# Mixture of experts behind attention: slot results scattered in token order instead of stored and gathered

### What is the reference?

```python
logits = x @ w_router
top_logits, top_idx = jax.lax.top_k(logits, TOPK)          # 2 of 8 experts per token
scores = jax.nn.softmax(top_logits, axis=-1)
...
for e in range(E):
    m = (eid == e).astype(x.dtype)[:, None]
    h1 = permuted * m @ fc1_w[e]
    proj, gate = jnp.split(h1, 2, axis=-1)
    out_perm = out_perm + jax.nn.silu(proj) * gate @ fc2_w[e]
unperm = jnp.zeros_like(out_perm).at[sorted_idx].set(out_perm)
moe_out = (unperm.reshape(-1, TOPK, orig_shape[-1]) * scores[:, :, None]).sum(axis=1)
shared = silu(hidden_states @ gate_w) * (hidden_states @ up_w) @ down_w
x = x + tanh(g_ffn[0]) * (moe_out + shared)
```

### Which lines change?

Each row scattered into slot_x now carries two more numbers: twice its token number, and the expert of its first choice. VectorE computes from them, once a slot's rows have been loaded, each row's place in token order: twice the token number, plus one if the slot's expert is not the first choice; padding rows go to a spill area behind. The store of each slot's result becomes one indirect scatter, issued by GpSimd, into token_y, where the two rows of a token lie side by side. Behind the slots four plain loads of 1 MB take the place of the 32 gathers; they wait for all slot results. Three shared batches run ahead of the slots and one behind, the shared result of the last batch is added after all tiles have been combined, and the output is stored from X in eight transfers of 256 KB instead of sixteen of 128 KB. VectorE's part of the slot loop is unrolled.

```diff
-    slot_x = nc.dram_tensor("slot_x", (ROWS, D), F32, kind="Internal").ap()
-    slot_y = nc.dram_tensor("slot_y", (SLOTS * P, D), F32, kind="Internal").ap()
+    DT = D + 2
+    slot_x = nc.dram_tensor("slot_x", (ROWS, DT), F32, kind="Internal").ap()
+    token_y = nc.dram_tensor("token_y", (2 * T + SLOTS * P, D), F32, kind="Internal").ap()
...
         X = sb("X", [P, NT, D])
-        CH = sb("CH", [P, NT, D])
-        ZERO = sb("ZERO", [P, D])
+        CH = sb("CH", [P, NT, DT])
+        ZERO = sb("ZERO", [P, DT])
...
 
-        XG = R4[:, 0:768].rearrange("p (s d) -> p s d", s=UN)
+        XG = R4[:, 3072:3072 + UN * DT].rearrange("p (s d) -> p s d", s=UN)
...
-        NGA = 8
-        GA = R3[:, 0:2 * NGA * D].rearrange("p (s k d) -> p s k d", s=NGA, k=2)
-        FO = R3[:, 4096:4096 + NGA * D].rearrange("p (s d) -> p s d", s=NGA)
+        GA = R3[:, :].rearrange("p (t k d) -> p t k d", t=NT, k=2)
 
...
         M2_AT = 2 * TB + 2
-        BE = B - 2
-        COMBINED = ((0, 1, 2, 2), (2, 2, 2, 0))
+        BE = B - 1
+        COMBINED = (0, 2, 3, 0)
...
+                    sp.wait_ge(dest_ready, j + 1)
                     sp.dma_start(XG[:, u, :], slot_x[rows_at(load_row[u], ROWS - P), :]).then_inc(xg_in[u], 16)
-                if not (first and u < 2):
-                    store_result(j - 2, (u - 2) % UN)
-
-            def store_result(j, u):
-                sp.wait_ge(y_ready, j + 1)
-                sp.dma_start(slot_y[bass.ds(j * P, P), :], YE[:, u, :]).then_inc(y_out[u], 16)
 
             over_slots(sp, slot_dmas)
-            for j in (SLOTS - 2, SLOTS - 1):
-                store_result(j, j % UN)
-
-            for t in range(NT):
-                b, q = divmod(t, TB)
-                sp.wait_ge(fo_ready, t + 1)
-                sp.dma_start(out[b, q * P:(q + 1) * P, :], FO[:, t % NGA, :]).then_inc(fo_out[t % NGA], 16)
-            for n in range(NGA):
-                sp.wait_ge(fo_out[n], 16 * (NT // NGA))
+
+            for u in range(UN):
+                sp.wait_ge(y_out[u], 16 * (SLOTS // UN))
+            for b in range(B):
+                sp.dma_start(GA[:, b * TB:(b + 1) * TB, :, :].rearrange("p t k d -> p t (k d)"),
+                             token_y[2 * b * S:2 * (b + 1) * S, :].rearrange("(t p k) d -> p t (k d)", p=P, k=2))\
+                  .then_inc(ga_in[b], 16)
+            for n in range(NT // 2):
+                b, h = divmod(n, 2)
+                if b < BE:
+                    sp.wait_ge(tile_ready, 2 * n + 2)
+                else:
+                    sp.wait_ge(base_ready, n + 1)
+                sp.dma_start(out[b, 2 * h * P:2 * (h + 1) * P, :].rearrange("(t p) d -> p t d", p=P),
+                             X[:, 2 * n:2 * n + 2, :]).then_inc(out_done, 16)
+            sp.wait_ge(out_done, 16 * (NT // 2))
...
-            nc.gpsimd.memset(ZERO[:, :], 0.0).then_inc(zero_ready, 1)
+            nc.gpsimd.memset(ZERO[:, 0:D], 0.0).then_inc(zero_ready, 1)
+            nc.gpsimd.memset(ZERO[:, D:D + 1], 16.0 * T).then_inc(zero_ready, 1)
+            nc.gpsimd.memset(ZERO[:, D + 1:DT], -1.0).then_inc(zero_ready, 1)
+            nc.gpsimd.iota(spill[:, :], [[P, SLOTS]], base=2 * T, channel_multiplier=1,
+                           allow_small_or_imprecise_dtypes=True).then_inc(tokens_in, 1)
+            nc.gpsimd.iota(CH[:, :, D], [[2 * P, NT]], base=0, channel_multiplier=2,
...
 
-            pool.wait_ge(pos_y_ready, 1)
-            for u in range(UN):
-                pool.wait_ge(y_out[u], 16 * (SLOTS // UN))
-            for t in range(NT):
-                for k in range(2):
-                    if t >= NGA:
-                        pool.wait_ge(fo_ready, t - NGA + 1)
-                    nc.gpsimd.indirect_dma_start(GA[:, t % NGA, k, :], None, slot_y,
-                                                 bass.IndirectOffsetOnAxis(ap=pos_y[:, t, k:k + 1], axis=0))\
-                        .then_inc(ga_in[2 * (t % NGA) + k], 16)
+            for j in range(SLOTS):
+                pool.wait_ge(dest_ready, j + 1)
+                pool.wait_ge(y_ready, j + 1)
+                nc.gpsimd.indirect_dma_start(token_y, bass.IndirectOffsetOnAxis(ap=dest[:, j:j + 1], axis=0),
+                                             YE[:, j % UN, :], None).then_inc(y_out[j % UN], 16)
 
...
                 step(nc.vector.tensor_copy(ixf[:, sl, :], ix8[:, sl, 0:2]))
+                step(nc.vector.tensor_copy(CH[:, sl, D + 1], ixf[:, sl, 0]))
...
-                                              tl[0:1, 3, :].unsqueeze(1).to_broadcast([1, SLOTS, E]), ALU.is_ge)])
-                many([nc.vector.tensor_tensor(ge[:, 1, :, :], ge[:, 0, :, :],
+                      nc.vector.tensor_tensor(ge[:, 0, :, :], io40[:, :].unsqueeze(2).to_broadcast([P, SLOTS, E]),
+                                              tl[:, 3, :].unsqueeze(1).to_broadcast([P, SLOTS, E]), ALU.is_ge)])
+                many([nc.vector.tensor_tensor(ge[0:1, 1, :, :], ge[0:1, 0, :, :],
...
                                               hop[:, :].unsqueeze(1).to_broadcast([1, SLOTS, E]), ALU.mult),
                       nc.vector.tensor_reduce(eidf[:, :], ge[:, 0, :, :], AX.X, ALU.add)])
-                step(nc.vector.tensor_reduce(rowf[:, :], ge[:, 1, :, :], AX.X, ALU.add))
+                step(nc.vector.tensor_reduce(rowf[:, :], ge[0:1, 1, :, :], AX.X, ALU.add))
                 nc.vector.scalar_tensor_tensor(out=row[:, :], in0=io40[0:1, :], scalar=float(P), in1=rowf[:, :],
                                                op0=ALU.mult, op1=ALU.add).then_inc(table_ready, 1)
-                nc.vector.tensor_scalar(eid[:, :], eidf[:, :], float(E - 1), None, ALU.min).then_inc(table_ready, 1)
-
-            def place_results():
-                step(nc.vector.tensor_tensor(shift[:, 0, :], tl[:, 3, :], tl[:, 0, :], ALU.subtract))
-                step(nc.vector.scalar_tensor_tensor(out=shift[:, 1, :], in0=shift[:, 0, :], scalar=float(P), in1=ecap[:, :],
-                                                    op0=ALU.mult, op1=ALU.subtract))
-                step(nc.vector.tensor_tensor(PM[:, :, :, :].rearrange("p t k e -> p (t k) e"), OH[:, :, :, :].rearrange("p t k e -> p (t k) e"),
-                                             shift[:, 1, :].unsqueeze(1).to_broadcast([P, 2 * NT, E]), ALU.mult))
-                step(nc.vector.tensor_reduce(back[:, :, :], PM[:, :, :, :], AX.X, ALU.add))
-                nc.vector.tensor_tensor(pos_y[:, :, :], posf[:, :, :], back[:, :, :], ALU.add).then_inc(pos_y_ready, 1)
+                nc.vector.tensor_scalar(eid[:, :], eidf[0:1, :], float(E - 1), None, ALU.min).then_inc(table_ready, 1)
 
             dve.wait_ge(consts, 9)
...
             hidden(1, 0)
-            place_results()
             for h in range(2):
...
 
-            def slot_products(it, u, first, last):
-                j = it * UN + u
+            def destination(j):
+                u = j % UN
+                dve.wait_ge(xg_in[u], 16 * (j // UN + 1))
+                nc.vector.scalar_tensor_tensor(out=destf[:, j:j + 1], in0=XG[:, u, D + 1:DT], scalar=eidf[:, j:j + 1],
+                                               in1=XG[:, u, D:D + 1], op0=ALU.not_equal, op1=ALU.add).then_inc(token_of, 1)
+                dve.wait_ge(token_of, j + 1)
+                nc.vector.tensor_tensor(dest[:, j:j + 1], destf[:, j:j + 1], spill[:, j:j + 1], ALU.min).then_inc(dest_ready, 1)
+
+            dve.wait_ge(tokens_in, 2)
+            destination(0)
+            for j in range(SLOTS):
+                it, u = divmod(j, UN)
                 dve.wait_ge(se_ready, j + 1)
                 wait(dve, he_t, j - UN + 1)
                 nc.vector.tensor_tensor(HE[:, u, :], SE[:, u, :], PS[:, 1 + u, IE:I2], ALU.mult).then_inc(he_ready, 1)
+                if j + 1 < SLOTS:
+                    destination(j + 1)
                 if u == UN - 1:
                     slot_result(it, 0)
-                elif not first:
+                elif it:
                     slot_result(it - 1, u + 1)
-
-            over_slots(dve, slot_products)
             for u in (1, 2):
                 slot_result(PASSES - 1, u)
 
             def combine(t):
-
-                n = t % NGA
-                dve.wait_ge(ga_in[2 * n], 16 * (t // NGA + 1))
-                dve.wait_ge(ga_in[2 * n + 1], 16 * (t // NGA + 1))
-                dve.wait_ge(base_ready, 2 * (t // TB + 1))
-                nc.vector.scalar_tensor_tensor(out=X[:, t, :], in0=GA[:, n, 0, :], scalar=scg[:, 0, t:t + 1],
-                                               in1=X[:, t, :], op0=ALU.mult, op1=ALU.add).then_inc(fo1, 1)
-                dve.wait_ge(fo1, t + 1)
-                if t >= NGA:
-                    dve.wait_ge(fo_out[n], 16 * (t // NGA))
-                nc.vector.scalar_tensor_tensor(out=FO[:, n, :], in0=GA[:, n, 1, :], scalar=scg[:, 1, t:t + 1],
-                                               in1=X[:, t, :], op0=ALU.mult, op1=ALU.add).then_inc(fo_ready, 1)
-
-
-            done = iter(range(NT))
```

(82 more changed lines are left out.)

### What did one profiled run look like?

How to read it: one execution, slowest core, us unless ns; L and a number is a source line. 1 busy time by engine, 2 the same in 40 slices (tenths; PEclk the granted TensorE clock), 3 DMA queues, 4 the chain that set the end, 5 groups by cost and what they waited for, 6 DMA issues and landing times.

```text
span 535.0 us, 7777 instructions
## 1 busy us (share of the span) xinstructions
PE 494.8 (92%) x2230; PEld 246.6 (46%) x2231; DVE 314.9 (59%) x722; ACT 224.5 (42%) x476; POOL 84.8 (16%) x95
## 2 busy tenths in 40 slices
PE   3999879999999999999987979988999999999884
PEld 2555312333333232333256745655666666664643
DVE  2754598898999888888268854522322222233264
ACT  1544307777777777777821110023323232331010
POOL 5160000000000000000000357710000000005772
PEclk9999968999999999999999798999999999999998
DMA  8576521489994222210000013421222222213553
GB/s 250 170 206 200 165 87 55 138 215 192 196 193 136 60 62 76 74 30 2 1 2 0 25 55 108 168 69 40 89 87 87 81 89 88 88 61 99 144 155 104
DMA packets 52336, 55.48 MB, mean 104 GB/s; under 512 B 8400, under 2 KB 46672, under 8 KB 52304
## 3 DMA queue, kind: packets, MB, share of 16 engines
q1 hardware_dynamic: 46768, 44.33, 29.2%
q0 software_dynamic: 3072, 8.39, 5.1%
q10 hardware_dynamic: 2464, 2.36, 1.5%
HBM read 35.27 MB, written 19.66 MB: 103 GB/s over the span
## 4 chain that ended last, share of the span: by engine, by line
PE 85%; DVE 7%; issue 3%; POOL 2%; DMA 1%; ACT 1%; SPq 0%; DVEq 0%
PE PS L1281 13%; PE PS L1057 12%; PE PS L976 12%; PE PS L1112 11%; PE PS L1175 9%; PE PS L1270 6%; PE PS L1187 5%; PE PS L1027 5%; PE PS L1004 3%; PE PS L1067 2%; PE PS L1262 2%; PE PS L1255 2%; POOL slot_x L416 1%; DMA w_v<-in_WvT_dram 1%; PE PS L1090 1%
## 5 line engine op out<-in xcount | busy, mean ns | idle before, releaser
L614 DVE TENSOR_REDUCE nmax<-PS 128x1 f32<-128x512 f32 x256 | 161.9, 682 | 13.0 <-PE PS L976 12.3
L516 ACT ACTIVATE R<-PS 128x512 f32<-128x512 f32 x256 | 132.6, 602 | 37.0 <-PE PS L1112 37.0
L976 PE MATMUL PS<-R 96*128 96x512 bf16 x256 | 101.2, 399 | 3.4 <-DVE nmax L614 2.2
L1112 PE MATMUL PS<-R 98*128 98x512 bf16 x256 | 87.3, 384 | 1.1 <-ACT R L516 1.0
L1281 PE MATMUL PS<-R 128*128 x156 | 73.6, 594 | 1.5 <-ACT R L574 1.0
L1057 PE MATMUL PS<-R 128*32 128x512 f32 x512 | 68.2, 605 | 0.0
L909 DVE TENSOR_TENSOR R<-R,PS 128x256 f32<-128x256 f32 x39 | 16.4, 422 | 69.0 <-ACT R L571 43.5
L433 POOL DMA_INDIRECT R<-slot_y,pos_y x32 | 31.5, 984 | 145.7 <-DMA slot_y<-R 136.3
L976 PEld LDWEIGHTS PS<-R 96*128 96x128 bf16 x256 | 25.2, 99 | 61.5 <-DVE nmax L614 46.3
L571 ACT ACTIVATE R<-PS 128x256 f32<-128x256 f32 x39 | 15.0, 384 | 80.3 <-PE PS L1281 80.3
L410 POOL TENSOR_TENSOR rstd<-var_eps,minus_half 128x4 f32<-128x4 f32 x4 | 4.1, 1015 | 255.2 <-DVE var_eps L597 255.2
(11 more groups left out here) (130 smaller groups left out, 510.1 us busy)
## 6 DMA issues: line engine op xcount, KB each, us to landing
R<-q_parts SPq DMA_DIRECT2D x96, 64.0 KB, 2.8
R<-k_parts SPq DMA_DIRECT2D x96, 64.0 KB, 2.8
R<-slot_x SPq DMA_DIRECT2D x39, 128.0 KB, 2.0
slot_y<-R SPq DMA_DIRECT2D x39, 128.0 KB, 1.7
R<-in_fc_w_dram SPq DMA_DIRECT2D x8, 512.0 KB, 4.1
k_parts<-R SPq DMA_DIRECT2D x8, 384.0 KB, 2.6
q_parts<-R SPq DMA_DIRECT2D x8, 384.0 KB, 2.5
fc<-in_fc_w_dram SPq DMA_DIRECT2D x8, 256.0 KB, 4.9
```

The lines of the kernel that those rows point to most:

```text
L516: nc.scalar.activation(PT[:, kt, j, :], PS[:, (G * (TB * i + kt) + j) % 3, :], ACT.Exp).then_inc(exp_done, 1)
L614: nc.vector.tensor_reduce(nmax[:, i % 2, j * TB + qt:j * TB + qt + 1], PS[:, smax_bank(n), :], AX.X, ALU.max, negate=True).then_inc(max_re ...
L976: mm(PS[:, smax_bank(n), :], QS[g][0:KS, j, qt * P:(qt + 1) * P], KST[g][0:KS, j, :], start=True, stop=True).then_inc(smax_done, 1)
L1112: mm(PS[:, n % 3, :], KST[g][0:KM, j, kt * P:(kt + 1) * P], QS[g][0:KM, j, :], start=True, stop=True).then_inc(st_done, 1)
```

### How fast was the old version?

| what | value |
|---|---|
| time, median of three runs (lowest to highest) | 537.86 us (537.29 to 537.91) |
| time of the profiled execution | 536.76 us |
| its span in the profile | 535.0 us |
| mean granted TensorE clock | 0.97 |
| busy share of the span: PE, DVE, ACT, POOL | 92%, 59%, 42%, 16% |
| chain of work that ended last: share on PE | 85% |
| slot loop on TensorE | 362.1 to 482.8 us, 3.02 us per slot |
| gathers on GpSimd, 32 issues | 485.8 to 526.8 us |

### What happened to the run time?

Change in run time: +0.71%.

The changed kernel takes 541.34 us (median, 539.31 to 543.12) beside 537.29 us of the kernel before: 1.0071 times its time, 95% interval 1.0054 to 1.0088. It became slower by 4 us, where 2 us less were forecast. Its profiled execution took 542.25 us.

A forecast was written before the change was run, and what follows sets the result against it. TensorE was taken as the bound: slots end near 503.7, TensorE near 526, loads and VectorE combinations reach 530.6, and the store ends near 533.2, 2 us under 535.0. Predicted 535.2 us, from 531.5 to 540.

The forecast's parts named there:

- The slots end near 503.7: End of the slot loop: 482.8 us before, one shared batch of 22.3 us moved ahead, its 1.46 us gap gone.
- the sum: Timeline up to the slots' end: the earlier 482.8 us plus the moved 22.3 us batch, less its 1.46 us gap.
- the 1.46 us gap: Before the moved shared batch's down product: 1.46 us should vanish, that product standing inside the next batch's gate and up products.
- the small operations of the slot loop: Slot loop: two small VectorE operations per slot should hide; one GpSimd scatter per 3.02 us slot fits a 2.4 us landing.
- The tail: Behind the slots: scatter, four loads arriving 513 to 524, sixteen VectorE combinations, additions to 530.6, last store ending near 533.2.
- The first load: Behind the slots: last result landed by about 507, first 1 MB load arriving at 513, at 3.7 us per MB.
- The feared case: Four loads behind the slots at half rate beside stores: last lands near 537, time about 547, milder 540; slower 0.23.

### Why was the prediction wrong?

The forecast was 535.2 us, about 2 us faster; the kernel takes 541.34 us, 4 us slower. The main cause: the change slowed the part ahead of the slots, which the forecast took as untouched, by 5.7 us in the pair of traces, while the new second half is worth nothing (194.9 us beside 195.1). Two side effects of the carried numbers, shifted buffers and a longer routing chain, make the loss, and part of it shows as a lower granted clock of TensorE. With 96 unused bytes that put the work areas back on multiples of 256 bytes, and with the carried numbers kept off the routing chain, the same kernel takes 0.9995 (0.9979 to 1.0012) of the time before.

- **"The slots end near 503.7": wrong, 510.6.** This step carried the miss of 6.9 us, in two terms. One is the front (attention and routing), which the sum carried over from the kernel before: 5.5 us of the miss. Cutting the traces at the first down product of the shared expert, 195.1 us lay behind it before and 194.9 after, so the loss lay ahead of it. The other is the 1.46 us gap that was to vanish because the down product would stand inside the next batch's gate and up products. The gap only moved: TensorE waited 1.44 us inside that batch, at 374.8 us. VectorE adds the shared result of one batch to X before it takes up the next batch's first product, so it stands still until the down product ends (373.4 us), and TensorE, two gate and up products ahead by then, has to wait for it.
- **Shifted addresses, left out of the sum.** Two more numbers per row moved four large buffers by 160 bytes per partition. The share of time of the transfers on the main queue rose from 29.2% to 31.0% though they moved fewer bytes (43.47 instead of 44.33 MB), and the attention operands landed in 3.2 us instead of 2.8. TensorE waited 0.4 to 1.6 us in attention for the transfer of the row maxima in the four profiles with shifted areas, and at most 0.3 us in the four without; attention took 180.1 to 181.7 us in the former and 179.3 to 180.0 in the latter, all at full clock. Realigning alone brought the ratio from 1.0071 to 1.0026. Shifting the kernel before alone gave only 1.0014 (0.9992 to 1.0036), so the size is known as 0.1 to 0.45%, no closer. The Trainium skill, "DMA: Bandwidth & Descriptors", section "How a descriptor splits into AXI transactions", says of reads that a descriptor which does not start on a multiple of 256 bytes also fetches the unused bytes ahead of its start, and that these cost beats. For the stores, which read from the shifted areas, the traces agree in direction: the 384 KB stores of the keys landed in 2.6 us in the kernel before and in 3.0 in its shifted copy. The loads, which write to these areas, landed in 2.8 and 3.2 us (keys); of writes that section says nothing. Whether 64 bytes would be enough was not tried.
- **The carry on the routing chain, left out too.** The forecast counted the small operations of the slot loop, which did hide (3.02 us per slot before and after), and not those of the routing, where nothing hides. There a copy of 0.21 us per batch stands ahead of the placing, and a wait in front of each scatter. From the placing of the first batch to the last rstd (the reciprocal deviation of the second layer norm, on which the last batch waits) it took 10.6 us before, 11.6 to 11.7 in four profiles with the carry and 12.05 in a fifth. No copy stands in this stretch: GpSimd started 0.92 to 0.95 us behind the placing instead of 0.31, and its first issue took 1.7 us instead of 1.25; of the changed code only the wait stands there. Why a wait that has long been met costs this much is not shown. The remaining 0.4 us of the fifth profile is one issue of 1.37 us instead of 0.96; such an issue also occurs without the carry (1.47 us in the kernel before, shifted, with 11.1 us for the stretch). TensorE's wait for the last batch's rows rose from 1.4 us to 2.3 to 2.4, and fell to 1.3 with copies and wait out of the chain. The carried columns alone, in the kernel before, cost 1.0035 (1.0020 to 1.0050); moving copies and wait out of the chain took the realigned kernel from 1.0026 to 0.9995. What each of the two costs by itself was not measured.
- **The granted clock, taken as unchanged.** TensorE's clock stands at full speed (2.4 GHz) or at half of it. In the front it is low, before and after the change, once near 70 us, at a wait of 1.1 us, and twice in the routing, around TensorE's longest waits there (3.7 us, then 1.4 and 2.4 us, before; 3.9 us, then 2.3 and 2.1 us, after). In the changed kernel's trace it was low for longer: the mean share of full speed was 0.61 instead of 0.69 from 68 to 90 us, and 0.87 instead of 0.91 in the routing. The first sixteen products also ran at half their later pace for longer, and took 6.3 us instead of 5.1. Over all eight profiles the part ahead of the first product with the values took 84.5 to 85.7 us at 0.69 and 86.3 to 86.6 at 0.61, and the routing with the carry 76.9 to 77.1 us at 0.91 and 77.9 and 78.5 at 0.87. So I estimate that about half of the pair's loss goes with the clock: 1.8 us in the first part, 1.2 of them in the first sixteen products, and 0.8 to 1.6 in the routing. It differs between executions of the same kernel: a second profile of the changed kernel has 5.4 us for these products, 0.69 and 0.87. But it is lower in the changed kernel's runs as a whole, 0.967 in the median over the execution beside 0.970 before, and 0.970 again with areas realigned and carry off the chain. At an equal 0.967 the changed kernel takes 541.4 us (six runs) and the one before 539.5 (eight runs), 1.9 us of the 4. That the added waits lower the clock fits this, but no run changed the clock by itself, so it is argued and not shown.
- **The tail: right.** 29.5 us were forecast from the last slot to the end, 29.9 measured. The first load landed at 520.4, 9.8 us behind the last slot where 9.3 were forecast, VectorE combined sixteen tiles to 536.4, and the last store ended at 540.5. The feared case, loads at half the rate, did not come.
- **Why the gain was small to begin with.** Before the change, TensorE stopped 7.5 us before the end (527.5 of 535.0); after, 7.0 us (533.5 of 540.5), since sixteen combinations now queue behind the first load. Moving a batch ahead of the slots moves work and removes none. With two batches behind the slots the combinations ended first, and the changed kernel fell from 541.3 to 539.0 us with both handicaps still in it; its profile shows 1.1 us of this behind the first down product (193.8 instead of 194.9) and a routing at the higher clock (0.91).

What stays open: how the loss divides among addresses, carry and clock. Of the 1.8 us ahead of the first product with the values (84.5 and 86.3 us) 1.2 are the first sixteen products and the rest comes with the lower clock near 70 us. The second profile of the changed kernel has 84.8 us there, so this term varies from run to run, and none of it is put down to the change.

### What carries over to other kernels?

A buffer that grows by a few bytes moves everything allocated behind it: look at the start addresses of what the transfers touch, and pad. Data that ride along for a later stage are paid where they are written; put those writes and their waits where the engine idles, not between steps of a serial chain. And cut both traces at the same instructions before explaining a difference: here the cut showed at once that the part that was rewritten was not the part that changed. Compare the granted clock of each stretch as well: two profiles of the changed kernel differ by 1.5 us in their first stretch, at 0.61 and 0.69 of full speed, and a cause read from one pair of traces then looks larger than it is.

### What was not expected of the hardware?

- The shift by 160 bytes raised the transfer time of equal bytes by 7% (29.2% to 31.2% of the span, the spans within 0.3%), for packets of about 1 KB.
- Behind the cast of the positions GpSimd's first scatter started after 0.92 us and took 1.68 us in the changed kernel, the same with realigned areas, and 0.30 and 1.22 us once the wait stood elsewhere and the copies were moved. The later issues took 0.96 us in all cases but one or two.
- The first 16 products of a run, released after 8.7 to 9.0 us, took 5.1 to 6.6 us over the eight profiles, and 5.4 and 6.3 us in two profiles of one program: they start 0.43 us apart until 11.8 to 14.6 us, and 0.21 us apart from there.
